# Edge chunks sent and masked in halves, one row-constant transfer, and hinted last branches in a graph attention kernel

### What does this kernel compute?

```python
def _L0_gnn_ref(X, A, W_fc, b_fc, w_att, b_att):
    H = X @ W_fc + b_fc                       # X: 8192 x 256, A: 8192 x 8192 int32
    d = H.shape[1]
    s_src = H @ w_att[:d]
    s_dst = H @ w_att[d:]
    scores = s_src[:, None] + s_dst[None, :] + b_att
    scores = jnp.where(A > 0, scores, jnp.float32(NEG_INF))
    alpha = jax.nn.softmax(scores, axis=1)
    return alpha @ H

x = _layernorm(x + _L0_gnn_ref(x, adj, ...), axis=-1)
```

### What was edited?

Every chunk of edges, not only the first, is sent as two transfers of 512 KB, each with a semaphore of its own, and ScalarE waits for each half ahead of its part of the mask. The first block of nodes is issued on ScalarE's queue. Weights, bias and the scalar bias come in one tensor that the host has laid out in 128 equal rows (1 transfer of 3,076 bytes a row, in place of three, of which two were broadcast), after chunk 15 and no longer after chunk 10. Other node blocks are issued up to some slots later (the last of a segment always third from the end of the segment before). The sum over nodes is folded a slot earlier and multiplied in three pieces in place of two; the small guard moves two slots back. The first maximum is finished ahead of the first mask, with 24 more warm-up matmuls behind its broadcast. ScalarE leaves its last normalisations until all transposes are copied. The last branch of each engine gets a hint that is placed at the engine's start.

```diff
-WARM_UP, WARM_ON = 23, 24
-SOURCE_SLOT, BIAS_SLOT, SUM_SLOT, GUARD_SLOT, FOLD_SLOT = 6, 14, 9, 25, 26
-ROW_LOADS_AFTER = 10
+WARM_UP, WARM_ON, WARM_LAST = 23, 24, 24
+SOURCE_SLOT, BIAS_SLOT, SUM_SLOT, FOLD_SLOT, GUARD_SLOT = 6, 19, 9, 25, 27
+ROW_LOADS_AFTER = 15
...
-    return first + min(q - SEG_START[s], max(0, slots - 3))
+    return first + max(0, slots - 3 - (SEG_START[s + 1] - 1 - q))
...
-SPREAD_AT = (None, 1, 3, 6, 11, 17, 24)
-SPREAD_BANK = (0, 0, 1, 4, 2, 3, 5)
+SPREAD_AT = (None, 1, 3, 6, 12, 18, 24)
+SPREAD_BANK = (0, 0, 1, 4, 5, 6, 7)
...
-TOTAL_BANKS = (6, 7)
+TOTAL_PIECES = ((6, 0, SIDE - E1), (7, SIDE - E1, 2 * (SIDE - E1)), (5, 2 * (SIDE - E1), D))
...
-        def raw_there(n):
-            return raw_in[n % RAW], 16 * (n // RAW + (n % RAW > 0))
+        def raw_there(n, part):
+            return raw_in[n % RAW][part], 16 * (n // RAW + 1)
...
+        @contextmanager
+        def general_path(engine, ahead, name):
+
+            again = engine.value_load(flag[0:1, 0:1], min_val=0, max_val=1)
+            engine.br_cond(again == 0, name, block.end_bb).branch_hint(ahead)
+            with nc.body(name, valid_engines=[engine.engine]):
+                yield
+                engine.br(block.end_bb)
...
+            ahead = sp.mark_branch_hint_location()
...
-            load_nodes(0)
             for n, (b, h) in enumerate(CHUNKS):
...
+                for part in range(PARTS):
+                    sp.dma_start(raw[:, n % RAW, mask_part(part)], adjT[b, h, :, mask_part(part)]).then_inc(raw_in[n % RAW][part], 16)
...
-                    sp.dma_start(raw[:, n % RAW, :], adjT[b, h]).then_inc(raw_in[n % RAW], 16)
                 if n == ROW_LOADS_AFTER:
-                    sp.dma_start(Wsb[:, :, :], W.rearrange("p (k d) -> p k d", k=KD)).then_inc(w_in, 16)
-                    sp.dma_start(bx[:, :], b_fc.to_broadcast([P, D])).then_inc(b_in, 16)
-                    sp.dma_start(batt[:, :], b_att.to_broadcast([P, 1])).then_inc(b_in, 16)
+                    sp.dma_start(row_consts[:, :], W_b).then_inc(consts_in, 16)
...
-            again = sp.value_load(flag[0:1, 0:1], min_val=0, max_val=1)
             sp.wait_ge(stored, 16 * 4)
-            with sp.If(again == 0):
+            with general_path(sp, ahead, "general_sp"):
...
-                act.wait_ge(*raw_there(n))
                 if n >= MSK:
                     act.wait_ge(mm_done, n - MSK + 1)
                 for part in range(PARTS):
+                    act.wait_ge(*raw_there(n, part))
...
+            act.dma_start(x_all[:, 0:JT, :], x_nodes[0].rearrange("p (t d) -> p t d", t=JT)).then_inc(x_in[0], 16)
...
-                if on_act(r - 2):
-                    normalise_act(act, fast, r - 2)
-            normalise_act(act, fast, RT - 2)
+            for r in range(IT, RT - 1):
+                normalise_act(act, fast, r)
...
             start_top(0)
+            finish_top(0)
             for t in range(JT):
-                if t == 1:
-                    finish_top(0)
-                dve.wait_ge(raw0_in[t // 2], 16)
+                dve.wait_ge(*raw_there(0, t * PARTS // JT))
...
-                if n == FOLD_SLOT + 1:
+                if n == FOLD_SLOT + 2:
                     keep_prior()
...
                 pe.wait_ge(fold_set, 1)
+                pe.wait_ge(rescaled[1], IT * (SEGS - 1))
...
             broadcast_top(0)
+            warm_up(WARM_LAST)
```

More of the change, by code:

```diff
@@ L1 @@
-from contextlib import ExitStack
+from contextlib import ExitStack, contextmanager
 from math import e as EULER, log
@@ L75, in score_slot, with build @@
     first, slots = AT[(SEG_START[s - 1], 0)], 2 * SEG_BLOCKS[s - 1]
-    return first + min(q - SEG_START[s], max(0, slots - 3))
+    return first + max(0, slots - 3 - (SEG_START[s + 1] - 1 - q))
 def top_slot(s):
     return score_slot(SEG_START[s + 1] - 1)
-SPREAD_AT = (None, 1, 3, 6, 11, 17, 24)
-SPREAD_BANK = (0, 0, 1, 4, 2, 3, 5)
+SPREAD_AT = (None, 1, 3, 6, 12, 18, 24)
+SPREAD_BANK = (0, 0, 1, 4, 5, 6, 7)
 SPREADS = {n: s for s, n in enumerate(SPREAD_AT) if s}
-TOTAL_BANKS = (6, 7)
+TOTAL_PIECES = ((6, 0, SIDE - E1), (7, SIDE - E1, 2 * (SIDE - E1)), (5, 2 * (SIDE - E1), D))
 SCORED_IN = {n: [q for q in range(1, NB) if score_slot(q) == n] for n in range(NCH)}
 TOP_STARTS = {top_slot(s): s for s in range(1, SEGS)}
-def build(nc, x_nodes, adjT, WT, W, b_fc, b_att, out):
+def build(nc, x_nodes, adjT, WT, W_b, out):
     with ExitStack() as ctx:
@@ L109, in build @@
         ZT = sb("ZT", [P, 2, D])
-        Wsb = sb("Wsb", [P, KD, D])
+        row_consts = sb("row_consts", [P, KD * D + D + 1])
         att_WT = sb("att_WT", [P, ATT + KD * (D + 1)])
@@ L114, in build @@
         ws = sb("ws", [P, D + 1])
-        bx = sb("bx", [P, D])
-        batt = sb("batt", [P, 1])
         ones = sb("ones", [P, P])
@@ L150, in build @@
         banks = ctx.enter_context(nc.psum_tensor("banks", [P, 8, 512], F32))
+        Wsb = row_consts[:, 0:KD * D].rearrange("p (k d) -> p k d", k=KD)
+        bx, batt = row_consts[:, KD * D:KD * D + D], row_consts[:, KD * D + D:KD * D + D + 1]
         wt_in = [sem("wt_in0"), sem("wt_in1")]
-        w_in, b_in = sem("w_in"), sem("b_in")
-        raw0_in = [sem("raw0_in0"), sem("raw0_in1")]
+        consts_in = sem("consts_in")
         x_in = [sem(f"x_in{b}") for b in range(NB)]
-        raw_in = [sem(f"raw_in{s}") for s in range(RAW)]
+        raw_in = [[sem(f"raw_in{s}_{part}") for part in range(PARTS)] for s in range(RAW)]
         warm_set, const_set, ident_set = sem("warm_set"), sem("const_set"), sem("ident_set")
@@ L316, in _ @@
                     sp.wait_ge(*mask_made(n - RAW))
+                for part in range(PARTS):
+                    sp.dma_start(raw[:, n % RAW, mask_part(part)], adjT[b, h, :, mask_part(part)]).then_inc(raw_in[n % RAW][part], 16)
                 if n == 0:
-                    for part in range(2):
-                        at = slice(part * CW // 2, (part + 1) * CW // 2)
-                        sp.dma_start(raw[:, 0, at], adjT[b, h, :, at]).then_inc(raw0_in[part], 16)
                     for q in SCORED_IN[0]:
                         load_nodes(q)
-                else:
-                    sp.dma_start(raw[:, n % RAW, :], adjT[b, h]).then_inc(raw_in[n % RAW], 16)
                 if n == ROW_LOADS_AFTER:
-                    sp.dma_start(Wsb[:, :, :], W.rearrange("p (k d) -> p k d", k=KD)).then_inc(w_in, 16)
-                    sp.dma_start(bx[:, :], b_fc.to_broadcast([P, D])).then_inc(b_in, 16)
-                    sp.dma_start(batt[:, :], b_att.to_broadcast([P, 1])).then_inc(b_in, 16)
+                    sp.dma_start(row_consts[:, :], W_b).then_inc(consts_in, 16)
             store(sp, fast, 0, IT, stored)
@@ L347, in _ @@
         def _(pool):
+            ahead = pool.mark_branch_hint_location()
             nc.gpsimd.memset(ones[:, :], 1.0).then_inc(const_set, 1)
@@ L375, in _ @@
             pool.wait_ge(flag_set, 1)
-            with pool.If(pool.value_load(flag[0:1, 0:1], min_val=0, max_val=1) == 0):
+            with general_path(pool, ahead, "general_pool"):
                 for h in range(HALVES):
@@ L386, in _ @@
         def _(act):
+            ahead = act.mark_branch_hint_location()
             def exponentials():
@@ L434, in _ @@
                 transposed(act, fast, r)
-                if on_act(r - 2):
-                    normalise_act(act, fast, r - 2)
-            normalise_act(act, fast, RT - 2)
+            for r in range(IT, RT - 1):
+                normalise_act(act, fast, r)
             act.wait_ge(flag_set, 1)
-            with act.If(act.value_load(flag[0:1, 0:1], min_val=0, max_val=1) == 0):
+            with general_path(act, ahead, "general_act"):
                 for n in range(HALVES * NB):
@@ L454, in _ @@
         def _(dve):
+            ahead = dve.mark_branch_hint_location()
             def scores(q):
@@ L541, in keep_prior @@
                 dve.wait_ge(prior_mm, 1)
-                for k, r in enumerate(TOTAL_BANKS):
-                    nc.vector.tensor_scalar(prior[:, k * P:(k + 1) * P], side(r), TINY, None, ALU.mult).then_inc(prior_set, 1)
+                for r, c0, c1 in TOTAL_PIECES:
+                    nc.vector.tensor_scalar(prior[:, c0:c1], bank(r)[:, E1:E1 + c1 - c0], TINY, None, ALU.mult).then_inc(prior_set, 1)
             def guard_parts():
@@ L551, in guard_parts @@
                                         apply_absolute_value=True).then_inc(guard_set, 1)
-                dve.wait_ge(w_in, 16)
-                nc.vector.tensor_reduce(guard[:, G_W:G_W + 1], Wsb[:, :, :].rearrange("p k d -> p (k d)"), AX.X,
+                dve.wait_ge(consts_in, 16)
+                nc.vector.tensor_reduce(guard[:, G_W:G_W + 1], row_consts[:, 0:KD * D], AX.X,
                                         ALU.max, apply_absolute_value=True).then_inc(guard_set, 1)
-                for c, value in enumerate((wd[:, D:D + 1], ws[:, D:D + 1], batt[:, :])):
```

(33 more changed lines are left out.)

### What did one profiled run look like?

The page is one execution under the profiler, slowest core; times in us unless marked ns, Lnnn a source line. Parts: engine busy times, 40 slices in busy tenths (PEclk is TensorE's granted clock), DMA queues, the critical chain, the costliest instruction groups (busy, mean ns, idle before and its releaser), DMA issues.

```text
span 166.2 us, 3184 instructions; the slowest of 8 cores (162.6 to 166.2 us)
## 1 busy us (share of the span) xinstructions
PE 138.6 (83%) x1147; PEld 116.3 (70%) x1147; DVE 112.9 (68%) x394; ACT 109.1 (66%) x165; POOL 31.0 (19%) x57
## 2 busy tenths in 40 slices
PE   7918959687399993999999999969999799999820
PEld 6805848476288882788878888748887688887610
DVE  2259495923839595648999979898779713474840
ACT  3016498759867943995987977859989994601320
POOL 2000301400080005200000870000550000141440
PEclk9995999999999999699999999999999999999975
DMA  4899999999999999999999999999999930001121
GB/s 72 196 337 338 325 342 332 345 327 313 331 348 337 255 214 343 339 336 320 358 357 342 339 340 320 281 318 351 339 339 361 377 122 0 2 4 65 63 96 40
DMA packets 8372, 43.90 MB, mean 264 GB/s; under 512 B 1056, under 2 KB 1696, under 8 KB 4384
## 3 DMA queue, kind: packets, MB, share of 16 engines
q1 hardware_dynamic: 8352, 43.65, 80.0%
HBM read 42.60 MB, written 1.05 MB: 263 GB/s over the span
## 4 chain that ended last, share of the span: by engine, by line
DMA 56%; PE 24%; ACT 7%; DVE 4%; issue 3%; SPq 2%; POOL 1%; ACTq 0%
DMA raw<-in_adjT 56%; PE banks L734 19%; ACT mask L416 5%; PE banks L239 3%; PE banks L224 1%; DVE G L505 1%; ACT G L399 1%; SPq L303 1%; POOL rstd L269 1%; ACT banks L407 1%; DVE y L249 1%; DVE stats L254 1%; SPq L320 1%; SPq L307 0%; PE banks L727 0%
## 5 line engine op out<-in xcount | busy, mean ns | idle before, releaser
L734 PE MATMUL banks<-G,mask 128*128 128x257 f16 x1024 | 120.7, 277 | 13.5 <-ACT mask L416 10.0
L734 PEld LDWEIGHTS banks<-G,mask 128*128 128x128 f16 x1024 | 100.5, 99 | 31.4 <-issue 10.0
L416 ACT ACTIVATE mask<-raw,step_bias 128x1024 f16<-128x1024 int32 x62 | 67.5, 1140 | 17.1 <-DMA raw<-in_adjT 16.9
L505 DVE SCALAR_TENSOR_TENSOR G<-x_all,e,G 128x256 f16<-128x256 f32 x64 | 26.8, 481 | 12.3 <-ACT G L399 12.2
L399 ACT ACTIVATE G<-x_all,e 128x256 f16<-128x256 f32 x64 | 27.1, 497 | 6.1 <-POOL e L369 4.1
L364 POOL TENSOR_TENSOR rescale<-euler,top_drop 128x1 f32<-128x1 f32 x6 | 4.6, 769 | 98.4 <-DVE top_drop L489 98.4
L466 DVE CUSTOM_DVE_ANT_0 junk_dve<-x_all,wd 128x256 bf16<-128x256 f32 x60 | 21.7, 420 | 0.0
L369 POOL TENSOR_TENSOR e<-euler,above 128x4 f32<-128x4 f32 x15 | 18.1, 1221 | 0.0
L532 DVE TENSOR_TENSOR xsum<-xsum,x_all 128x1024 f32<-128x1024 f32 x14 | 17.1, 1219 | 0.0
L513 DVE TENSOR_SCALAR banks<-banks,rescale 128x257 f32<-128x257 f32 x24 | 10.0, 485 | 9.6 <-PE banks L734 8.5
L231 ACT ACTIVATE ZT<-banks 128x256 f32<-128x256 f32 x8 | 3.0, 379 | 12.3 <-PE banks L224 12.3
(11 more groups left out here) (65 smaller groups left out, 67.6 us busy)
## 6 DMA issues: line engine op xcount, KB each, us to landing
raw<-in_adjT SPq DMA_DIRECT2D x31, 1024.0 KB, 18.1
x_all<-in_x_nodes SPq DMA_DIRECT2D x16, 512.0 KB, 20.1
raw<-in_adjT SPq DMA_DIRECT2D x2, 512.0 KB, 9.1
out<-y SPq DMA_DIRECT2D x1, 512.0 KB, 2.6
Wsb<-in_W SPq DMA_DIRECT2D x1, 256.0 KB, 18.3
out<-y SPq DMA_DIRECT2D x1, 256.0 KB, 2.5
out<-y SPq DMA_DIRECT2D x2, 128.0 KB, 1.9
att_WT<-in_WT SPq DMA_DIRECT2D x1, 130.5 KB, 2.6
```

The source lines that it names most:

```text
L416: nc.scalar.activation(mask[:, n % MSK, at], raw[:, n % RAW, at], ACT.Sigmoid, bias=step_bias[:, 0:1], scale=200.0).then_inc(mask_set, 1)
L505: nc.vector.scalar_tensor_tensor(out=g[:, t, 1, 0:D], in0=x_all[:, j, :], scalar=e[:, j:j + 1], in1=g[:, t, 0, 0:D], op0=ALU.mult, op1=ALU ...
L734: return nc.tensor.matmul(bank(h * IT + i)[:, 0:E1], mask[:, n % MSK, at:at + P], g_slot(b)[:, t, part, 0:E1], start=(b == 0 and t == 0 an ...
```

### What were the times without the change?

| what | before |
|---|---|
| median of 3 runs (lowest to highest) | 168.89 us (168.72 to 169.99) |
| the profiled execution, its time | 168.33 us |
| its span on the slowest core | 166.2 us |
| TensorE matmuls, busy | 138.6 us (83%) |
| VectorE, busy | 112.9 us (68%) |
| ScalarE, busy | 109.1 us (66%) |
| read from HBM | 42.60 MB |
| transfers of edges of 1 MB, count and median time from issue to landing | 31, 18.1 us |
| last stores of 128 KB, from issue to landing | 1.9 us |

### What did the forecast say?

The prediction took the stream of edges to bound the kernel where the change acts. Its terms summed to 5.6 us, of which it took 4.6 because ScalarE may hold TensorE back: 164.3 us, range 161.5 to 167.5 us.

### Did it help?

The kernel now needs 2.5% more time.

The changed kernel is slower. Its median is 173.4 us (172.18 to 174.11) against 168.81 us for the kernel before on the same chip, a ratio of 1.025 (95% interval 1.017 to 1.033). The profiled execution took 172.9 us. Medians are of all executions, while ratios leave out those in which one die was slowed at a lower clock (179.8 us once, against a median of 171.63 us), so a ratio need not be the quotient of its two medians.

The account below looks back on a forecast made before the run.

Parts of the forecast that it names:

- The half chunk: TensorE starts on half the rows, 512 KB or about 1.5 us earlier; 1.3 us counted together with later node loads.
- The strongest way to no gain: Edge stream: 4 KB rows move 6% fewer bytes per second, costing 8 us, ending near 171 us; slower had chance 0.07.
- Node loads a slot later: Later node loads let the chunk at 109 us in earlier; 1.3 us counted together with half chunks.
- The constants: Row constants at 56 to 62 us: one transfer of whole rows gives back 2.2 us of 2.5 us lost.
- the fold: Sum over nodes folded a slot earlier: TensorE's wait of 1.3 us for it mostly vanishes, 0.8 us gained.
- the branches: After the flag at 161.11 us: hints may save 1.0 us of the 3 us of branches and closing.
- the start: Start of the kernel, with first nodes on another queue: a gain of 0.3 us at most.
- the dip at the constants: Transfers at 56 to 62 us at 190, 118 and 280 GB/s against about 340: 0.86 MB or 2.5 us lost.
- The tail behind the flag: From the flag written at 161.11 us to span end at 166.2: last store 1.9 us, then branches and closing.

### Why was the prediction wrong?

The time was forecast at 164.3 us with a range of 161.5 to 167.5; it is 173.4 us. The main cause is that each half chunk takes every second 4 KB of a chunk in HBM. With nothing changed but the order of the edges in HBM, so that a half is an unbroken 512 KB, the changed kernel falls from 175.66 to 169.08 us on one chip, from 2.9% slower than the kernel before to 1.5% faster. In the kernel before, half chunks alone cost 5.3% (180.99 us), and with unbroken halves 0.2% (171.63 us).

**The half chunk.** The prediction counted a gain: a half lands 1.5 us earlier "at that rate", 340 GB/s, and with the later node loads that was to give 1.3 us. This is the step that failed. The rate was taken from whole chunks in rows of 8 KB and does not hold for the halves: on one chip, from 16 to 62 us, the changed kernel moves 306 GB/s in the median of its cores and with unbroken halves 326, the transfer engines being fully busy in both. On the slowest cores a half of 512 KB lands 19.3 us after its issue with gaps and 17.9 us without. The loss goes through to the end. From 134 to 142 us, where the stream runs out, the slowest core still moves 2.3 MB with gaps and 0.6 MB without (348 and 235 GB/s over 4 us each, against 149 and 7). At 327 GB/s the difference is an estimated 5.2 us of stream, and the span is 5.8 us longer (173.3 against 167.5 us).

The early half itself seems to be real but small. Two unbroken halves took 168.5 us, one transfer of the same rows 169.68 us, which puts it near 1.2 us. Rows of 4 KB take that back: the one transfer in rows of 4 KB has a ratio to the kernel before of 0.993, one in rows of 8 KB 0.976, a difference of 1.7 points or 2 to 3 us. In both figures that transfer of 4 KB rows also has to join two rows that lie 512 KB apart in HBM, and how much of them is due to this was not tried. On balance two unbroken halves are no gain over whole chunks (0.985 against 0.976 in the changed kernel, 1.002 against 1 in the kernel before); with gaps the sum is heavily negative.

The Trainium skill, page DMA: Bandwidth & Descriptors, section Rules for kernel authors, asks for "128 partitions, ≥1 MiB per DMA" for the highest bandwidth. The runs agree only in part: with the node loads in their old slots, undoing the halves won 9 us (175.13 to 166.11), but transfers of 512 KB that are unbroken in HBM were not slower than 1 MB in the same rows of 4 KB (168.5 and 169.68 us). Size alone was not what counted here.

**The strongest way to no gain.** The prediction named rows of 4 KB and a rate lower by 6%, ending near 171 us, and gave slower a chance of 0.07. The direction and nearly the size were right: 306 is 6% under 326 GB/s. But the mechanism named was only the smaller part of it: the row length costs 2 to 3 us at most, the gaps 6.6 us. The chance was too low. No row of the trace bounded the rate of the changed transfers, because before only the first of 32 chunks went in halves, and the whole sum hung on that rate.

**Node loads a slot later.** A slot is the place of small work, by chunk number. The later slots were counted as a small gain together with the halves, and they are a loss of 1.6 us: with whole chunks, the late slots took 167.72 us and the slots of before 166.11, and TensorE waited 5.7 and 3.1 us for a new maximum. The chain of the changed kernel shows how. The scores of a segment's last block now fall into a slot in which VectorE first prepares the low part of the next block, and that waits for ScalarE's high part, which stands behind a mask that waits for its transfer: mask at 119.48 us, G of ScalarE at 120.53, G of VectorE at 121.06, scores only at 122.66, and at 124.41 the values from which the maximum is spread (diag). Ahead of this spread TensorE stood still for 2.1 us.

**The constants, the fold and the branches.** Together these parts gave somewhat more than was forecast; none was tried by itself. Without half chunks and late slots the rest of the change takes 166.11 us, a ratio of 0.966, which is 5.8 us below the 171.89 us of the kernel before on that chip; the prediction had 2.2, 0.8, 1.0 and 0.3 us for these parts and the start, 4.3 in all. In that kernel the dip at the constants, 2.5 us of transfers, is gone: 333 GB/s from 54 to 62 us, and 322 from 76 to 82 us, around where the one transfer now lands. The wait of 1.3 us for the fold is gone. The tail behind the flag is 3.95 us in place of 5.1; in the changed kernel it is 3.2. Added up, these make an estimated 4.9 us; where the rest comes from was not measured.

**The start.** It was to give up to 0.3 us. The first constants now land 5.3 us after their issue and took 2.6 us before; the first nodes, now issued on ScalarE's queue at the same moment, come in beside them. The first products start at 14.5 us and no longer at 13.2. What this does to the end was not tried by itself. The Trainium skill, page DMA: Bandwidth & Descriptors, section Rules for kernel authors, says of spreading transfers over several issuing engines that they all run on the same 16 DMA engines and interleave; the later landing of the constants agrees with it.

**What stays open.** Why halves with gaps move fewer bytes per second was not settled, nor why the rate suffers mainly in the first 62 us. With gaps TensorE also worked at a lower clock: the slowest core was granted 0.96 of the full 2.4 GHz from 16 to 62 us and 0.95 from 62 to 125 us, and 1.00 in both without gaps. The same 1,024 products took 122.2 and 117.9 us, and the waits for masks 11.1 and 8.1 us. In the first profile of the changed kernel the clock was at 0.50, that is 1.2 GHz, from 90 to 92 us, after TensorE had done nothing from 88 to 90 us. So the lower clock goes with the longer waits; how much of the 6.6 us it adds by itself was not tried.

### What carries over to other kernels?

When a transfer is cut in two to start work earlier, lay the pieces out so that each is unbroken in HBM. In this kernel, whose stream already fills the transfer engines, there was no room for a less regular read, and a full share of busy engines said nothing about the bytes they moved: 302 and 331 GB/s from 16 to 62 us, both at a share of 1.00. Price a new transfer shape by its own rate, not by that of the shape it replaces, and when the whole sum rests on that rate, let the chances say so. Before moving small work by a slot, read what stands ahead of it in the same engine's order: an even and an odd slot can differ by a wait for another engine's whole queue.

### What did the runs show of the hardware that was not expected?

- The same 512 KB to 128 partitions in rows of 4 KB: with a gap of 4 KB behind each row in HBM it landed 19.3 us after its issue, unbroken 17.9 us (medians of 64 on the slowest cores, with the transfers queued ahead), on a busy stream of eight cores; the kernel took 175.66 and 169.08 us.
- Three transfers of constants of 256 KB, 128 KB (broadcast) and 0.5 KB (broadcast) held the stream of the kernel before at 118 to 280 GB/s from 56 to 62 us with the engines fully busy. One transfer of 384.5 KB with the same numbers, landing at 80.3 us, left 322 GB/s from 76 to 82 us in the kernel with whole chunks and the slots of before.
- One transfer of 1 MB in rows of 4 KB (two a partition, 512 KB apart in HBM) against rows of 8 KB: 323 against 334 GB/s in the slowest core's stretch from 16 to 62 us and 328 against 329 from 62 to 125 us; the ratio to the kernel before was 0.993 against 0.976.
